# A four-layer float32 network on one core: zeros, heads and masks of tile 0 placed anew among three engines, and another order and halves in the last tile

## The chip, the cores and the metric

One core of a Trainium2 chip. Its engines run side by side and are tied only by semaphores: TensorE (PE; PEld is its weight load), VectorE (DVE), ScalarE (ACT), GpSimd (POOL) and SyncE (SP), which issues the transfers. The metric is the device time of one execution in microseconds, the median over runs.

## The reference

A batch of 2 × 2048 tokens of 128 features goes through four layers, each followed by adding its input and normalising over the features:

```python
x = _layernorm(x + _L0_attn_ref(...))   # linear attention, 16 heads of 8, chunks of 128 tokens
x = _layernorm(x + _L0_ffn_ref(...))    # int8 product, one scale for the whole activation
x = _layernorm(x + _L1_attn_ref(...))   # a gated recurrence over the 2048 tokens of a row
x = _layernorm(x + _L1_ffn_ref(...))    # 8 experts, the best 2 weighted, and a shared one

# attention, per chunk, with phi = elu + 1 on q and k
A = jnp.einsum('bhid,bhjd->bhij', q, k) * mask
num = jnp.einsum('bhij,bhjd->bhid', A, v) + jnp.einsum('bhid,bhde->bhie', q, S)
den = jnp.sum(A, axis=-1) + jnp.einsum('bhid,bhd->bhi', q, z) + EPS
S = S + jnp.einsum('bhjd,bhje->bhde', k, v)

# the last layer
h = jax.nn.silu(jnp.einsum('tc,ech->eth', xf, W1)) * jnp.einsum('tc,ech->eth', xf, W2)
y = jnp.einsum('eth,ehc,te->tc', h, W3, w)
```

## The kernel before

The tokens are cut into 8 tiles (NT) of 512, each of four subtiles or chunks of 128. A first stage runs attention over all tiles, then one scale for all activations is found, and a second stage runs the other three layers, in which the tiles overlap: while tile t is in the last layer (`moe_tile`), t+1 and t+2 are in the layers before it. Nothing is scheduled by a planner: each engine has its own program, written out by hand, and waits on semaphores. So the order of an engine's work is the order in which its block's functions are called.

Precision: a float32 product is made of three products of a high and a low part (`product3`), so most operands need a high part (a copy to another type) and a low part (a subtraction). `xT_hi`, `xT_lo` are those of the transposed input, `hid_hi`, `hid_lo` those of the last layer's hidden block.

The start. For tile 0, TensorE turns x, projects v, q and k, turns k and spreads three rows of parameters over the partitions (`rows_spread`, copied by ACT in `rows_out` to `rows_bc`). The scores of a chunk multiply qT by `k_heads`, four copies of kT, in which `in_quad` keeps one quarter of the features each; POOL makes them in `split_heads`. The scores are masked by VectorE (`mask`) with `causal_half`, four spans copied from `causal` (`causal_spans`). `v_own` holds v with zeros around each head's own columns: POOL clears it and sets its ones (`attention_zeros`, once for each of two buffers p), ACT copies v's parts into it (`own_values`, sixteen copies a tile), and `attend` multiplies it by the masked scores. `key_values` multiplies `k_tok` and `k_first` by v, and `keep_values` stores the result.

The last layer has 14 blocks (NJ) a tile: `up` makes gate and hidden products of a block three blocks ahead of `down`, which sums into the bank of y. Between them ACT makes the silu (`block_silu`), VectorE the products (`block_product`), ACT the high part (`block_high`) and POOL the low part (`block_low`; VectorE that of the very last block). After the tile, y is copied to `yT`, turned back, added to the input (`finish`), and normalised into `x4` (`finish_stats`, `norm_std`, `finish_norm`), in the midst of the next tile's blocks. `norm_at_once(k, t)` picks a shorter form for some tiles: VectorE makes the variance, POOL only the power, and VectorE and ACT share the four subtiles. SP stores each finished tile.

In the last tile, the norm of the tile before it stands in POOL's program at block 8 and in ACT's at blocks 10 and 11:

```python
if j in (10, 11) and begun:
    finish_norm(t - 1, j - 10)
```

## Time and profile before

| what | value |
|---|---|
| median of 3 runs | 545.37 us (544.9 to 546.18) |
| the profiled execution | 545.77 us, its span 544.0 us |
| busy of the span | PE 91%, PEld 73%, DVE 73%, ACT 60%, POOL 57% |
| mean granted clock of TensorE | 0.978 |
| the chain that ended last | PE 47%, DVE 17%, issue 13%, POOL 10%, ACT 9% |

Shares are means over stages with different limits. The chain goes back from the last instruction, at each step to what released it. A granted clock of 1 stands for 2.4 GHz, one of 0.5 for 1.2 GHz. Times in the rows below count from the start of the span.

### The profile page before, as it was taken

What the parts mean: (1) busy time and instruction counts of PE and PEld (TensorE: products, weight loads), DVE (VectorE), ACT (ScalarE), POOL (GpSimd) and SP (SyncE); (2) the same over time, 40 slices, a digit from 0 to 9 for tenths busy, and PEclk for the clock granted to TensorE, in tenths of its full rate; (3) what the DMA queues carried; (4) which work ended last, traced back from release to release, by engine and by line L of the source; (5) the groups of instructions that cost most, each with busy time, mean ns of one, the idle gap of its engine ahead of it and who ended that gap; (6) DMA issues with size and microseconds to landing.
All of it is one profiled execution on the core that took longest, in us unless ns stands there. A gap on an engine that the chain in (4) does not pass through costs nothing.

```text
span 544.0 us, 12688 instructions
## 1 busy us (share of the span) xinstructions
PE 492.6 (91%) x4293; PEld 395.6 (73%) x4293; DVE 395.2 (73%) x1100; ACT 325.0 (60%) x713; POOL 307.7 (57%) x416
## 2 busy tenths in 40 slices
PE   4899999999999697889999999999999999999993
PEld 3688888888887465667877677777677777777781
DVE  2276587686687776766887887887887887787673
ACT  3654765765762334357657657757757756756543
POOL 6744464364374113267576576676676667567562
PEclk9699999999999899989999999999999999999998
DMA  5610000000000000000000000000000000000001
GB/s 142 146 43 2 20 22 3 22 22 3 2 4 2 1 1 2 1 1 0 2 1 2 19 1 1 21 1 1 19 2 1 21 0 2 20 1 15 6 0 39
DMA packets 15061, 8.36 MB, mean 15 GB/s; under 512 B 1587, under 2 KB 14998, under 8 KB 14998
## 3 DMA queue, kind: packets, MB, share of 16 engines
q1 hardware_dynamic: 14998, 7.56, 5.2%
q8 instruction: 34, 0.56, 0.4%
q14 instruction: 29, 0.24, 0.2%
HBM read 5.46 MB, written 2.10 MB: 14 GB/s over the span
## 4 chain that ended last, share of the span: by engine, by line
PE 47%; DVE 17%; issue 13%; POOL 10%; ACT 9%; POOLq 1%; DVEq 0%; DMA 0%; SPq 0%; ACTq 0%
PE bank L1478 7%; PE bank0to L1553 5%; POOL hid_lo L970 5%; PE bank L1570 4%; PE bank L1595 4%; PE bank0to L1482 4%; PE bank0to L1486 4%; PE bank0to L1483 4%; PE bank L1482 3%; PE bank L1486 3%; PE bank L1483 3%; ACT x L581 3%; POOL rstd L929 3%; ACT hid_hi L693 2%; DVE cell L1279 2%
## 5 line engine op out<-in xcount | busy, mean ns | idle before, releaser
L970 POOL TENSOR_TENSOR hid_lo<-hid,hid_hi 128x512 fp32r<-128x512 f32 (+1 forms) x111 | 143.9, 1297 | 99.2 <-ACT hid_hi L693 95.4
L1401 DVE TENSOR_TENSOR gu<-bank0to,w_bc 128x512 f32<-128x512 f32 x88 | 60.7, 690 | 35.3 <-PE bank0to L1486 33.5
L1482 PE MATMUL bank0to<-x3T_hi,w_hi 128*128 128x512 f32 (+1 forms) x192 | 78.9, 411 | 0.0
L1486 PE MATMUL bank0to<-x3T_lo,w_hi 128*128 128x512 f32 (+1 forms) x192 | 76.4, 398 | 0.0
L1483 PE MATMUL bank0to<-x3T_hi,w_lo 128*128 128x512 f32 (+1 forms) x192 | 76.2, 397 | 0.0
L693 ACT ACTIVATE hid_hi<-hid 128x512 fp32r<-128x512 f32 (+1 forms) x112 | 70.0, 625 | 6.4 <-DVE hid L1409 6.0
L1068 DVE TENSOR_TENSOR scores<-bank0to,causal_half 128x768 f32<-128x768 f32 x32 | 30.6, 957 | 41.7 <-PE bank0to L1553 41.5
L1405 DVE TENSOR_TENSOR hid<-gu,bank0to 128x512 f32<-128x512 f32 x64 | 44.0, 688 | 21.4 <-ACT bank0to L682 19.8
L682 ACT ACTIVATE bank0to<-bank0to 128x512 f32<-128x512 f32 x64 | 37.6, 588 | 31.0 <-PE bank0to L1486 30.9
L1482 PE MATMUL bank<-hid_hi,w_hi 128*128 128x512 f32 (+1 forms) x112 | 45.1, 402 | 0.3 <-ACT hid_hi L693 0.3
L1486 PE MATMUL bank<-hid_lo,w_hi 128*128 128x512 f32 (+1 forms) x112 | 44.6, 398 | 0.7 <-POOL hid_lo L970 0.7
L1483 PE MATMUL bank<-hid_hi,w_lo 128*128 128x512 f32 (+1 forms) x112 | 44.5, 397 | 0.0
L1486 PEld LDWEIGHTS bank0to<-x3T_lo,w_hi 128*128 128x128 f32 (+1 forms) x192 | 36.1, 188 | 9.2 <-DVE x3T_lo L1331 0.3
L511 ACT ACTIVATE v_own<-v_tok 32x128 f32<-32x128 f32 x128 | 40.7, 318 | 3.0
L1483 PEld LDWEIGHTS bank0to<-x3T_hi,w_lo 128*128 128x128 f32 (+1 forms) x192 | 36.2, 189 | 7.5
L1482 PEld LDWEIGHTS bank0to<-x3T_hi,w_hi 128*128 128x128 f32 (+1 forms) x192 | 36.1, 188 | 7.4
L1553 PE MATMUL bank0to<-qT,k_heads 32*128 32x64 f32 (+1 forms) x1024 | 35.8, 277 | 1.6 <-issue 1.6
L1553 PEld LDWEIGHTS bank0to<-qT,k_heads 32*128 32x128 f32 x1024 | 32.3, 190 | 6.7 <-issue 3.7
L929 POOL TENSOR_TENSOR rstd<-var_eps,minus_half 128x4 f32<-128x4 f32 x28 | 31.5, 1125 | 4.5 <-POOL minus L926 0.5
L1595 PE MATMUL bank<-scores,v_own 128*36 128x64 f32 (+1 forms) x1024 | 30.0, 213 | 0.0
L1595 PEld LDWEIGHTS bank<-scores,v_own 128*36 128x36 f32 x1024 | 26.5, 117 | 4.7 <-issue 0.3
L839 POOL TENSOR_SCALAR a_var<-a_mv 128x4 f32<-128x4 f32 x7 | 1.4, 197 | 47.0 <-DVE a_mv L1122 47.0
(230 smaller groups left out, 1183.6 us busy)
## 6 DMA issues: line engine op xcount, KB each, us to landing
x_cur<-in_L_attn_x_dram SPq DMA_DIRECT2D x8, 256.0 KB, 2.8
out_dram<-x SPq DMA_DIRECT2D x8, 256.0 KB, 2.3
w_ff<-in_L_ffn_W_dram SPq DMA_DIRECT2D x2, 704.0 KB, 6.0
w_ff<-in_L_ffn_W_dram SPq DMA_DIRECT2D x8, 88.0 KB, 4.9
w_ff<-in_L_ffn_Ws_dram SPq DMA_DIRECT2D x2, 176.0 KB, 6.6
w_nat<-in_L_attn_W_dram SPq DMA_DIRECT2D x1, 256.0 KB, 3.4
w_raw<-in_L_ffn_weight_int_dram SPq DMA_DIRECT2D x1, 128.0 KB, 4.4
w_ff<-in_L_ffn_Ws_dram SPq DMA_DIRECT2D x1, 128.0 KB, 4.9
```

The source lines that it names most:

```text
L511: nc.scalar.activation(v_own[p][32 * r:32 * r + 32, :, QUADS * b:QUADS * (b + 1), r, 0:D], v_tok[p][32 * b:32 * b + 32, :, r::4, 0:D], ACT ...
L693: nc.scalar.activation(hid_hi[b][0:m], hid[b][0:m], ACT.Copy).then_inc(s["hi_ready"], 1)
L929: nc.gpsimd.tensor_tensor(rstd[k][:], var_eps[k][:], minus_half[:], ALU.pow).then_inc(rs_r[k], 1)
L970: nc.gpsimd.tensor_tensor(hid_lo[b][0:m], hid[b][0:m], hid_hi[b][0:m].bitcast(F32), ALU.subtract)\
L1401: nc.vector.tensor_tensor(gu[j % 2][:], ps_u[j % 2][:], w_bc[p][:], ALU.mult)\
L1405: nc.vector.tensor_tensor(hid[b][:], gu[j % 2][:], ps_g[j % 3][:], ALU.mult)\
L1478: return nc.tensor.transpose(dst, src, ident[0:src.shape[0], 0:src.shape[0]])
L1482: nc.tensor.matmul(o, w1, x_hi, start=first, stop=False)
L1483: nc.tensor.matmul(o, w0, x_hi, start=False, stop=False)
L1486: return nc.tensor.matmul(o, w1, x_lo, start=False, stop=last)
L1553: ins = nc.tensor.matmul(ps_scores[:, g, at:at + span], k_heads[p][rows, 4 * n + b, :, :].rearrange("p r j -> p (r j)"), qT[p][rows, end - ...
L1595: ins = nc.tensor.matmul(ps_numT[rows, end - size:end], v_own[p][:, n, QUADS * b + g, :, :].rearrange("p r d -> p (r d)"), scores[:, g, at ...
```

## The change

At the start: POOL no longer makes xT_lo of tile 0; VectorE does, right behind the weights' low part. POOL clears the state first and then the zeros of both buffers, all ahead of the heads; it makes two of tile 0's four heads and VectorE the other two (`first_heads`). VectorE copies the spans of the mask ahead of q, and masks chunk 0 before it keeps its values. ACT makes half of tile 0's `own_values` ahead of the copies of k and `rows_out` behind them, and TensorE's wait for `rows_bc` moves from ahead of the first scores into `sums_turned(0)`.

At the end: tile 6 gets the shorter form of the output norm as well, with POOL's part at block 6 of tile 7, VectorE's at blocks 5 and 7, ACT's at block 8. The last `up` stands one place ahead. After the last block the copy of y, the turn, the sum, the statistics, the power, the norm and the store are done in two halves of two subtiles each.

```diff
         def norm_at_once(k, t):
-            return t == (NT - 1 if k == 3 else 0)
+            return t >= NT - 2 if k == 3 else t == 0
...
@@ SP
-            for t in range(0, NT):
+            for t in range(NT - 1):
                 store(t)
-            sp.wait_ge(s["out_stored"], 16 * NT)
+            sp.wait_ge(s["x4_ready"], SUB * (NT - 1) + 2)
+            sp.dma_start(out_tiles[NT - 1, :, 0:2, :], x4[:, 0:2, :]).then_inc(s["out_stored"], 16)
+            sp.wait_ge(s["out_shift"], 4)
+            sp.dma_start(out_tiles[NT - 1, :, 2:4, :], x4[:, 2:4, :]).then_inc(s["out_stored"], 16)
+            sp.wait_ge(s["out_stored"], 16 * (NT + 1))
...
@@ ACT
             front_k(0)
+            for b in range(2):
+                own_values(0, 0, b)
             front_ktok(0, 0)
-            rows_out()
-            for b in range(4):
+            for b in range(2, 4):
                 own_values(0, 0, b)
+            rows_out()
...
+            def last_sums_out():
+                act.wait_ge(s["down_ps"], NJ * NT)
+                act.wait_ge(s["y_ps"], NT - 1)
+                for half in range(2):
+                    tok = slice(2 * P * half, 2 * P * (half + 1))
+                    nc.scalar.activation(yT[:, tok], ps_y[:, tok], ACT.Copy).then_inc(s["yT_ready"], 1)
+
+            def last_normed():
+                act.wait_ge(s["out_stored"], 16 * (NT - 1))
+                act.wait_ge(s["out_shift"], 1)
+                for n in (0, 1):
+                    normed(n)
...
-                    if j in (10, 11) and begun:
+                    if last and j == 8:
+                        finish_norm(t - 1, 0)
+                    elif j in (10, 11) and begun and not last:
                         finish_norm(t - 1, j - 10)
...
@@ POOL
-            x_low(0)
             def attention_zeros(p):
...
-            attention_zeros(0)
             nc.gpsimd.memset(state[:], 0.0).then_inc(s["state_zero"], 1)
...
+            attention_zeros(0)
+            attention_zeros(1)
...
-                for r in range(4):
+                for r in range(4) if t else (2, 3):
                     nc.gpsimd.tensor_scalar(k_heads[p][:, :, r, :], kT[p][:].rearrange("p (q j) -> p q j", j=32),
...
             split_heads(0, 0)
-            attention_zeros(1)
             x_low(1)
...
-                    if j == 8 and not (isinstance(t, int) and t == 0):
+                    if j == (6 if last else 8) and not (isinstance(t, int) and t == 0):
                         norm_std(3, t - 1, LN_EPS)
...
-            norm_std(3, NT - 1, LN_EPS)
+            for half in range(2):
+                pool.wait_ge(ve_r[3], 2 * NT - 1 + half)
+                part = slice(2 * half, 2 * half + 2)
+                nc.gpsimd.tensor_tensor(rstd[3][:, part], var_eps[3][:, part], minus_half[:, part], ALU.pow)\
+                  .then_inc(s["out_rstd"], 1)
...
@@ DVE
+            def first_heads():
+                dve.wait_ge(s["k_ready"], 1)
+                for r in range(2):
+                    nc.vector.tensor_scalar(k_heads[0][:, :, r, :], kT[0][:].rearrange("p (q j) -> p q j", j=32),
+                                            in_quad[:, r:r + 1], None, ALU.mult).then_inc(s["kheads_p"], 1)
...
             split_turned(0)
+            dve.wait_ge(s["xThi_ready"], 1)
+            nc.vector.tensor_tensor(xT_lo[:], xT[:], xT_hi[:].bitcast(F32), ALU.subtract).then_inc(s["xTlo_ready"], 1)
+            dve.wait_ge(s["quad_ready"], 1)
+            causal_spans()
             front_q(0, 0)
             front_k(0, 0)
-            causal_spans()
+            first_heads()
             parameters()
+            mask(0)
             keep_values(0)
-            mask(0)
...
+            def last_half(p, half):
+                subs = (2 * half, 2 * half + 1)
+                part = slice(2 * half, 2 * half + 2)
+                dve.wait_ge(s["y_ps"], NT + half)
+                dve.wait_ge(nm_r[3], SUB * (NT - 1))
+                nc.vector.tensor_tensor(y_moe[:, part, :],
+                                        (ps_a, ps_b)[half][:].rearrange("p (s e) -> p s e", s=SUB)[:, part, :],
+                                        x3[p][:, part, :], ALU.add).then_inc(s["ymoe_ready"], 1)
...
+                for n in subs:
+                    nc.vector.bn_stats(stats[3][:, n, :], y_moe[:, n, :]).then_inc(st_r[3], 1)
...
+                nc.vector.tensor_scalar(var_eps[3][:, part], mv[3][:, part, 1], LN_EPS, None, ALU.add).then_inc(ve_r[3], 1)
...
+                    if last and j == 7:
+                        finish_half(t - 1)
...
             last_low()
-            finish(NT - 1, 1)
-            finish_stats(NT - 1)
+            last_half(1, 0)
+            last_half(1, 1)
+            out_shift(0)
+            out_shift(1)
+            last_normed()
...
@@ PE
             def sums_turned(c):
                 pe.wait_ge(s["numT_ready"], c + 1)
+                if c == 0:
+                    pe.wait_ge(s["rows_bc_ready"], 1)
...
             rows_spread()
-            pe.wait_ge(s["rows_bc_ready"], 1)
...
-                    if more:
+                    if more and not (last and nj == NJ - 1):
                         up(nt, np_, nj)
+                    if last and nj == NJ - 2:
+                        up(t, p, NJ - 1)
...
-            finish(NT - 1)
+            last_turned()
```

On POOL, the start of the program from the last constants to the heads of tile 0, before:

```order
L789 AFFINE_SELECT causal<-causal 32x64 x4
L796 TENSOR_TENSOR xT_lo<-xT,xT_hi 128x512
L801 MEMSET k_first 128x512
L802 MEMSET v_own 128x2304
L805 MEMSET v_own 32x64 x4
L809 MEMSET state 128x768
L810 MEMSET carry 128x1
L811 MEMSET keep 128x4
L812 MEMSET kv_own 128x512
L814 MEMSET keep 128x1
L831 TENSOR_SCALAR k_heads<-kT,in_quad 128x16x32 x4
```

The same place of the changed kernel:

```order
L831 MEMSET state 128x768
L832 MEMSET carry 128x1
L833 MEMSET keep 128x4
L834 MEMSET kv_own 128x512
L836 MEMSET keep 128x1
L824 MEMSET k_first 128x512
L825 MEMSET v_own 128x2304
L828 MEMSET v_own 32x64 x4
...
L855 TENSOR_SCALAR k_heads<-kT,in_quad 128x16x32 x2
L820 TENSOR_TENSOR xT_lo<-xT,xT_hi 128x512
```

The subtraction for xT_lo of tile 0 is gone (the one that is left is tile 1's), the second buffer's three memset groups, which the line of dots stands for, have come ahead of the heads, and two heads of four are left.

On DVE, the same stretch, from the low part of the weights to the first chunk's mask, before:

```order
L1021 TENSOR_TENSOR wT_lo<-wT,wT_hi 128x512
L1039 TENSOR_SCALAR exp_q<-exp_q 128x512
L1044 SCALAR_TENSOR_TENSOR qT<-bank,exp_q 128x512
L1049 TENSOR_SCALAR exp_k<-exp_k 128x512
L1054 SCALAR_TENSOR_TENSOR kT<-bank,exp_k 128x512
L1061 COPY causal_half<-causal 128x64
...
L1030 TENSOR_SCALAR gate_bh<-gate_b 128x3
L1078 TENSOR_TENSOR kv_own<-bank,head_of 128x4x36 x2
L1068 TENSOR_TENSOR scores<-bank0to,causal_half 128x768
```

And in the changed kernel:

```order
L1048 TENSOR_TENSOR wT_lo<-wT,wT_hi 128x512
L1221 TENSOR_TENSOR xT_lo<-xT,xT_hi 128x512
L1095 COPY causal_half<-causal 128x64
...
L1066 TENSOR_SCALAR exp_q<-exp_q 128x512
L1071 SCALAR_TENSOR_TENSOR qT<-bank,exp_q 128x512
L1076 TENSOR_SCALAR exp_k<-exp_k 128x512
L1081 SCALAR_TENSOR_TENSOR kT<-bank,exp_k 128x512
L1088 TENSOR_SCALAR k_heads<-kT,in_quad 128x16x32 x2
L1057 TENSOR_SCALAR gate_bh<-gate_b 128x3
L1102 TENSOR_TENSOR scores<-bank0to,causal_half 128x768
L1112 TENSOR_TENSOR kv_own<-bank,head_of 128x4x36 x2
```

xT_lo and the four span copies stand ahead of q, two heads stand behind kT, and the mask has changed places with the kept values.

On ACT, the end of the program, in which `bank` and `bank0to` are the gates of a block and hid_hi the high part of one, before:

```order
L682 ACTIVATE bank0to<-bank0to 128x512
L693 ACTIVATE hid_hi<-hid 128x512
L581 ACTIVATE x<-y_moe,shift,rstd 128x128 x2
L682 ACTIVATE bank0to<-bank0to 128x512
L693 ACTIVATE hid_hi<-hid 128x512
L581 ACTIVATE x<-y_moe,shift,rstd 128x128 x2
L693 ACTIVATE hid_hi<-hid 128x512
L698 ACTIVATE yT<-bank 128x512
L707 ACTIVATE x<-y_moe,shift,rstd 128x128 x2
```

And in the changed kernel:

```order
L707 ACTIVATE x<-y_moe,shift,rstd 128x128 x2
L688 ACTIVATE bank<-bank 128x512
L699 ACTIVATE hid_hi<-hid 128x512
L688 ACTIVATE bank0to<-bank0to 128x512
L699 ACTIVATE hid_hi<-hid 128x512
L688 ACTIVATE bank0to<-bank0to 128x512
L699 ACTIVATE hid_hi<-hid 128x512 x2
L715 ACTIVATE yT<-bank 128x256 x2
L707 ACTIVATE x<-y_moe,shift,rstd 128x128 x2
```

Two of tile 6's four norms are left on ACT and stand ahead of the silu of block 11; between the silu of the last block and the high parts stands nothing more, and the copy of y is in halves.

## Rows read from the trace of the kernel before

**Rows 1.** Timeline of PE, first 36 us: start us, us, what, [idle before <-releaser].

```profile
14.31 0.63 PE L1478 MATMUL bank<-ident,kT 128*128 128x128 f32 x4 [2.19 <-DVE kT L1054]
14.87 1.64 PE L1498 MATMUL bank<-rows,ones_row 1*128 1x384 f32 x2
18.13 1.93 PE L1553 MATMUL bank0to<-qT,k_heads 32*128 32x64 f32 x32 [1.61 <-issue]
...
26.19 1.09 PE L1553 MATMUL bank0to<-qT,k_heads 32*128 32x64 f32 x32
```

**Rows 2.** Busy time by stretch: PE, PEld, DVE, ACT, POOL, PEclk, DMA share, GB/s.

```profile
10.00:12.00 2.00, 2.00 (x6) 1.32 (x5) 0.04 (x1) 1.10 (x2) 1.99 (x2) 1.00 0.77 175
...
24.00:25.00 1.00, 1.00 (x17) 0.94 (x14) 0.00 (x0) 0.00 (x0) 1.00 (x2) 0.50 0.07 16
25.00:26.00 1.00, 1.00 (x11) 1.00 (x10) 0.00 (x0) 0.39 (x1) 1.00 (x1) 0.95 0.00 0
```

**Rows 3.** Timeline of POOL, first 36 us.

```profile
3.96 1.15 POOL L789 TENSOR_SCALAR_AFFINE_SELECT causal<-causal 32x64 f32<-32x64 f32 x4
...
9.51 0.53 POOL L801 MEMSET k_first<- 128x512 f32 x1
...
12.04 1.55 POOL L805 MEMSET v_own<- 32x64 f32 x4
13.65 0.74 POOL L809 MEMSET state<- 128x768 f32 x1
...
15.21 2.72 POOL L831 TENSOR_SCALAR k_heads<-kT,in_quad 128x512 f32<-128x512 f32 x4
...
20.41 0.99 POOL L805 MEMSET v_own<- 32x64 f32 x4
```

**Rows 4.** Timelines of DVE and ACT, first 36 us.

```profile
11.96 0.43 DVE L1039 TENSOR_SCALAR exp_q<-exp_q 128x512 f32<-128x512 f32 x1 [3.95 <-ACT exp_q L484]
...
14.09 0.93 DVE L1061 COPY causal_half<-causal 128x64 f32<-128x64 f32 x4
...
16.94 5.45 ACT L511 ACTIVATE v_own<-v_tok 32x128 f32<-32x128 f32 x16
...
25.35 0.39 ACT L524 ACTIVATE numT<-bank 100x256 f32<-100x256 f32 x1 [1.85 <-PE bank L1570]
```

**Rows 5.** Timeline of PE, last 40 us.

```profile
528.57 0.39 PE L1482 MATMUL bank<-hid_hi,w_hi 128*128 128x512 f32 x1
...
530.66 0.39 PE L1482 MATMUL bank<-hid_hi,w_hi 128*128 128x512 f32 x1
...
532.69 0.50 PE L1482 MATMUL bank<-hid_hi,w_hi 128*128 128x512 f32 x1 [0.25 <-ACT hid_hi L693]
...
534.14 0.50 PE L1486 MATMUL bank<-hid_lo,w_hi 128*128 128x512 f32 x1 [0.72 <-POOL hid_lo L970]
...
534.94 0.49 PE L1486 MATMUL bank<-hid_lo,w_hi 128*128 128x512 f32 x1
```

**Rows 6.** Timeline of ACT, last 40 us.

```profile
530.72 0.88 ACT L581 ACTIVATE x<-y_moe,shift,rstd 128x128 f32<-128x128 f32 x2 [1.54 <-POOL shift L932]
...
535.47 0.60 ACT L698 ACTIVATE yT<-bank 128x512 f32<-128x512 f32 x1 [1.53 <-PE bank L1486]
540.33 0.88 ACT L707 ACTIVATE x<-y_moe,shift,rstd 128x128 f32<-128x128 f32 x2 [4.27 <-DVE shift L1236]
```

**Rows 7.** Timeline of DVE, last 40 us.

```profile
536.81 0.69 DVE L1425 TENSOR_TENSOR y_moe<-bank,x 128x512 f32<-128x512 f32 x1 [1.93 <-PE bank L1478]
...
540.27 0.60 DVE L1240 TENSOR_SCALAR x<-y_moe,rstd,shift 128x128 f32<-128x128 f32 x2
```

**Rows 8.** POOL's powers: the last tile's (timeline), and the tile last_rstd: ns min/median/max.

```profile
539.03 1.01 POOL L919 TENSOR_TENSOR rstd<-var_eps,minus_half 128x4 f32<-128x4 f32 x1 [4.95 <-DVE var_eps L1232]
...
L911 POOL TENSOR_TENSOR last_rstd<-last_var,minus_half x4: 550/592/772, 176.7 to 188.5; 128x1 f32<-128x1 f32 x4
```

**Rows 9.** The page's transfers: count, KB each, median us from issue to landing.

```profile
out_dram<-x SPq DMA_DIRECT2D x8, 256.0 KB, 2.3
```

More of the change, by code:

```diff
@@ L309, in build_program @@
             "one_set v_ones state_zero ff_pad_zero w_tr w_tr_copied w8_cast w8T_ready rows_bc_ps rows_bc_ready "
-            "gate_bh_ready quad_ready router_hi router_ready ff_hi ff_split quad_zero "
-            "qquad_ready wT_hi_ready wT_split xThi_ready xTlo_ready xT_ps xT_ready q_ps expq_ready expq_min "
+            "gate_bh_ready quad_ready router_hi router_ready ff_hi ff_split out_rstd out_shift "
+            "wT_hi_ready wT_split xThi_ready xTlo_ready xT_ps xT_ready q_ps expq_ready expq_min "
             "q_ready k_ps expk_ready expk_min k_ready v_ps v_ready ktok_ps ktok_ready kfirst_zero kheads_p "
@@ L565, in _ @@
             front_k(0)
+            for b in range(2):
+                own_values(0, 0, b)
             front_ktok(0, 0)
+            for b in range(2, 4):
+                own_values(0, 0, b)
             rows_out()
-            for b in range(4):
-                own_values(0, 0, b)
             front_x(1)
@@ L698, in finish, with normed @@
                 nc.scalar.activation(yT[:], ps_y[:], ACT.Copy).then_inc(s["yT_ready"], 1)
+            def normed(n):
+                nc.scalar.activation(x4[:, n, :], y_moe[:, n, :], ACT.Identity, bias=shift[3][:, n:n + 1],
+                                     scale=rstd[3][:, n:n + 1]).then_inc(nm_r[3], 1)
+            def last_sums_out():
[9 more added lines that the diff above has]
+                    normed(n)
             def finish_norm(t, half):
@@ L706, in finish_norm @@
                     for n in (0, 1):
-                        nc.scalar.activation(x4[:, n, :], y_moe[:, n, :], ACT.Identity, bias=shift[3][:, n:n + 1],
-                                             scale=rstd[3][:, n:n + 1]).then_inc(nm_r[3], 1)
+                        normed(n)
                     return
@@ L756, in _ @@
             moe_tile(NT - 1, 1, last=True)
-            finish(NT - 1)
-            finish_norm(NT - 1, 0)
-            finish_norm(NT - 1, 1)
+            last_sums_out()
+            last_normed()
         @block.gpsimd
@@ L1231, in norm_var @@
                 dve.wait_ge(nm_r[k], SUB * t)
-                nc.vector.tensor_scalar(var_eps[k][:], mv[k][:, :, 1], eps, None, ALU.add).then_inc(ve_r[k], 1)
+                nc.vector.tensor_scalar(var_eps[k][:], mv[k][:, :, 1], eps, None, ALU.add)\
+                  .then_inc(ve_r[k], 2 if k == 3 else 1)
             def norm(k, t, dst, src, subs=range(SUB)):
@@ L1470, in _ @@
             last_low()
-            finish(NT - 1, 1)
-            finish_stats(NT - 1)
+            last_half(1, 0)
+            last_half(1, 1)
+            out_shift(0)
+            out_shift(1)
+            last_normed()
         @block.tensor
@@ L1818, in finish, with last_turned @@
                 ins.then_inc(s["y_ps"], 1)
+            def last_turned():
+                pe.wait_ge(s["wT_ready"], NT)
+                for half in range(2):
+                    pe.wait_ge(s["yT_ready"], NT + half)
+                    pe.wait_ge(s["ymoe_ready"], NT - 1)
+                    for n in (2 * half, 2 * half + 1):
+                        ins = turn((ps_a, ps_b)[half][:, P * n:P * n + P], yT[:, P * n:P * n + P])
+                    ins.then_inc(s["y_ps"], 1)
             def moe_tile(t, p, last=False):
```

23 lines of the change are left out of this document (20 added, 3 removed).

## The prediction

> **What bounds the kernel now.** I read the chain of waits first: TensorE holds nearly half of it and is busy in nearly every slice of the page, so the middle is TensorE's, and a placement on other engines can pay only where TensorE stands idle. I then read the timeline of TensorE for such places. There are two stretches: the first 25 us and the last 15 us.
>
> At the start TensorE idles twice [rows 1]. Of these gaps, 2.19 us waits for kT of tile 0, and 1.61 us lies ahead of the first scores at 18.13. The release of the second is not named, but the scores wait for four slices of k_heads, and POOL's four end at 15.21 + 2.72 = 17.93 [rows 3], 0.20 us before. POOL comes to them late since zeros stand in front. From 18.13 on I see no idle bracket on TensorE's rows; the second scores follow at 26.19. So what is gained at 18.13 is carried on, counted in the clock that TensorE then has. The windows give the granted clock as 0.50 until 25 us and 0.95 in the slice after: it returns at about 25.1 [rows 2], which is 6.9 us after the gap. What this costs is read from the same 32 score products: 1.93 us at 1.2 GHz and 1.09 us at 2.4 GHz [rows 1], a ratio of 1.77.
>
> At the end TensorE runs nine products in 2.09 us (528.57 to 530.66, so 0.232 each), and then waits: the last four blocks' twelve products should take 12 × 0.232 = 2.79 us and a tail of 0.16 (0.39 − 0.23), that is until 533.6, but they end at 534.94 + 0.49 = 535.43 [rows 5]. The waits are for hid_hi and hid_lo, and behind them stands ACT, which does half of tile 6's output norm at 530.72, in 0.88 us, just ahead of the last block's silu [rows 6]. After TensorE comes a serial tail, in which each engine works alone: ACT's copy at 535.47, VectorE's y_moe at 536.81, POOL's power at 539.03, the two norms until 541.21, and the store [rows 6 to 9].
>
> **The start, part by part.** POOL's zeros of the state take 15.21 − 13.65 = 1.56, those of one buffer pair 13.65 − 9.51 = 4.14 [rows 3]. Now all of them stand before the heads and x_low(0) is gone: 3.96 + 1.15 = 5.11, and 1.56 + 4.14 + 4.14 behind it, is 14.95. The second pair was quicker: its four corner memsets took 0.99 and not 1.55, so 14.4 is the other end. Two heads of four take 2.72 / 2 = 1.36: POOL is done at 15.8 to 16.3, and the scores can follow 0.2 later, 16.0 to 16.5.
>
> VectorE's two heads start behind kT, at about 14.3. This form, a product with a scalar of each partition in 32-element pieces, is not in the trace on VectorE; the nearest rows are a TENSOR_SCALAR of that size at 0.43 [rows 4] and a TENSOR_TENSOR at 0.69 [rows 7]. Either way they are done by 15.7. TensorE itself is in the product that spreads the rows until 14.87 + 1.64 = 16.51 [rows 1]; its wait for ACT's copy of that product is moved to sums_turned, far behind. So I put the first scores at **16.5**, 1.6 earlier.
>
> The moved work has cover. xT_lo (0.69, by the TENSOR_TENSOR row) and the span copies (0.93) now lie on VectorE in the 3.95 us that it waits for exp_q [rows 4]; without that cover q would wait up to 1.6. I count no gain from xT_lo, as TensorE was busy all of 10 to 12 us [rows 2]. ACT's sixteen copies of v_own take 5.45 [rows 4]; eight (2.73) now run in the gap ahead of the k_tok copies. They start before kT is ready, so they end by 17.0, and k_tok, two copies of 0.60 (the price of 512 columns [rows 6]), by 18.2, in front of the key products at 16.5 + 1.93 = 18.4. The other eight end by 20.9, and rows_bc right after, for which TensorE's sums_turned(0) and POOL's keep_residual now wait, both behind the tile's first chunk; before, they ended at 22.39, so all that follows them keeps its place relative to the scores.
>
> Then the clock. If it returned at 25.1 as before, the 1.6 us would be work at 2.4 GHz: 1.6 / 1.77 = 0.9 gained. If it returned 6.9 us after the gap that is then the last one, which ends at 14.31, it would be at 21.2: TensorE has done 4.7 of the 6.9 us of slow work, the rest takes 2.2 / 1.77 = 1.25, and it is 25.1 − 22.5 = 2.6 ahead. I take 22, nearer the second end, as the order of the work ahead of the rise is the same with one gap less: 25.1 − 22 − 1.4 / 1.77 gives **2.3**.
>
> One rule speaks against the heads in two parts. VectorE and POOL work on them side by side. The trace has a sign of what that may do: the same four corner memsets took 1.55 while VectorE worked and 0.99 while it waited [rows 3]. The Trainium skill (SBUF — State Buffer, Who interferes with whom) says that a tensor_scalar of VectorE in a two-port mode takes the port pair that POOL needs, for the whole instruction, and that the second to come waits until the first is done. The rows agree in direction, and it is the third rival below.
>
> **The end, part by part.** Tile 6's norm moves from blocks 8, 10 and 11 to blocks 6 to 8 of tile 7; POOL does one power in place of four small steps around one, VectorE gains a variance step, a shift and two norms, ACT loses two of four. ACT's wait for that shift has the silu of block 11 behind it, and hid of block 11 waits for that; but up runs three blocks ahead of down, so up to 0.9 us (ACT's two norms [rows 6]) is hidden there and costs as much where the lead is gone. The last up stands ahead of down of block 9, so its products end at 528.57 + 6 × 0.232 + 0.16 = 530.1. Two VectorE products (0.69 each), ACT's copy (0.60) and VectorE's subtraction (0.69) bring the last hid_lo to 532.9, with small waits 533.1; TensorE wants it at 530.66 + 11 × 0.232 = 533.2. That fits with 0.1 to spare, so TensorE ends at 533.6: **1.8** gained. Were it 0.5 late, 1.3.
>
> The tail in halves: before, 541.21 − 535.47 = 5.74, of which 0.60 copy, 0.74 to y_moe, 2.22 to the power, 1.01 power, 0.23 to the norms. Now a copy of 256 columns (0.39, as numT [rows 4]), about 0.45 to the first y_moe, then two half chains on VectorE. A half chain is 1.11 if it halves fully and 2.22 if it doesn't at all; I take 1.3, near the first, as its parts are eight per-subtile steps split four and four and one wide one. The power of two columns lies between 0.55 for one and 1.01 for four [rows 8]: 0.70. With 0.08 to start it, 0.23 to the norms and 0.60 for VectorE's two [rows 7]: 0.39 + 0.45 + 2.6 + 0.08 + 0.70 + 0.23 + 0.60 = 5.05. ACT's norms of the first half are done before. **0.7** gained, between 0 and 1.05. The second store issues when its half is done and lands as before (2.3 [rows 9]); I count nothing for its smaller size.
>
> The Trainium skill (DMA: Bandwidth & Descriptors, Anatomy of one DMA) puts a fixed 2.0 us on each transfer, so that halving 256 KB saves only the transport; by its fit that would be 0.3, an estimate. It leaves the sum as it is.
>
> **Sum.** 2.3 + 1.8 + 0.7 = 4.8 from 545.77, the profiled execution, is 541.0; from the median of the runs, 545.37, it would be 540.6. I forecast **540.9**.
>
> **Rivals.**
> 1. The clock comes back no sooner than before, at 25.1. The one rise that the profile shows is at a time, and nothing in it shows what it counts from. The start gives 0.9, the sum 3.4: 542.3. The Trainium skill (TensorE: Matmul & The Clock Gate, What's actually happening) says that the gate's observation does not begin anew with the kernel, so the point of the rise shifts from run to run; that speaks for a spread between this case and the forecast.
> 2. The end does not do what it says: POOL's or ACT's part of the last two blocks is still late, TensorE's waits stay, and only the halves pay. For it: the reserve is 0.1 us. Against: each step has a row. 2.3 + 0.7 = 3.0: 542.6.
> 3. POOL's heads stand until VectorE's are done at 15.7, end at 17.0, and the scores start at 17.2. With the clock as forecast the start gives 25.1 − 22 − 2.1 / 1.77 = 1.9: 541.3; with the clock as in rival 1 it gives 0.5: 542.7.
> 4. The first scores wait for something other than k_heads, as the unnamed release would allow; then only the end pays, 2.5: 543.2. Against: the 0.20 us between the heads and them.
> 5. Slower: with the order on TensorE anew the clock stays at 1.2 GHz longer. Each us of delay past 25.1 costs 1 − 1/1.77 = 0.44; the start's 0.9 and the end's 2.5 are used up at 25.1 + 3.4 / 0.44 = 32.8 us, and 1.1 lost at 35.3. Against it: the only low stretch ends 6.9 us after a gap, and there is a gap less now.
>
> **Chances.** Forecast 0.62, with 539.8 to 541.9 as its own range; rival 1 0.17; rival 2 0.07; rival 3 0.08; rival 4 0.03; rival 5 0.03. The range from 539.6 to 543.0 takes in the first four and leaves out rivals 4 and 5 and the edges. 0.2% is 1.1 us, about what a measurement of this kernel can tell from no change. Faster by more than that: 0.93. Within: 0.04, from rivals 4 and 5 in part. Slower: 0.03.
>
> **What the changed profile would show.** First scores at 16.3 to 16.6 with TensorE's gap ahead of them gone, VectorE's two heads at 0.4 to 0.7 each; the granted clock back between 21 and 23 us; the second scores at about 23.5 to 24. At the end no idle bracket on the last twelve products, ACT's norm of tile 6 two blocks before its old place, 5.0 from ACT's first yT copy to the last norm. I would be wrong if the clock's return moved differently, or if the last hid_lo came later than TensorE.

## The result, and the profile after

The changed kernel takes **542.93 us** (median of 6 runs, 542.71 to 543.42) against 545.75 us (544.64 to 546.25) for the kernel before on the same chips: a ratio of 0.9954 [0.9944, 0.9964], by which it is 2.5 us faster where the forecast said 4.5 to 4.8. The profiled execution took 542.71 us, its span is 541.0 us instead of 544.0, and the mean granted clock 0.977 instead of 0.978.

**The start.** The timeline of TensorE, which answers to [rows 1]:

```profile
15.09 1.08 PE L1558 MATMUL bank<-ident,kT 128*128 128x128 f32 x4 [3.13 <-DVE kT L1081]
16.10 1.64 PE L1578 MATMUL bank<-rows,ones_row 1*128 1x384 f32 x2
16.97 2.32 PE L1633 MATMUL bank0to<-qT,k_heads 32*128 32x64 f32 x32
...
25.70 1.09 PE L1633 MATMUL bank0to<-qT,k_heads 32*128 32x64 f32 x32
```

The gap ahead of the scores is gone, as forecast. But the gap ahead of it, for kT, has grown from 2.19 to 3.13 us, and the turn of k is now the first work at 1.2 GHz (1.08 us, before 0.63). The scores end at 16.97 + 2.32 = 19.29 instead of 20.06, 0.77 earlier, and the second scores begin only 0.49 earlier. A window, with the columns of [rows 2], shows the clock:

```profile
24.00:25.00 1.00, 1.00 (x7) 1.00 (x7) 0.00 (x0) 0.36 (x1) 1.00 (x1) 0.53 0.00 0
```

It returns at about 24.9 (0.53 in the slice that ends at 25), where before it was 25.1 and the forecast 22. It falls at about 14.7 (0.85 granted in 14:15), and before at 14.86 (0.93): not sooner to speak of, but the turn of k now stands behind the fall. What made kT late stands in the timelines of POOL and of VectorE:

```profile
10.85 2.03 POOL L825 MEMSET v_own<- 128x2304 f32 x1
...
15.23 1.64 POOL L855 TENSOR_SCALAR k_heads<-kT,in_quad 128x512 f32<-128x512 f32 x2 [0.86 <-DVE kT L1081]
```

```profile
11.88 1.27 DVE L1066 TENSOR_SCALAR exp_q<-exp_q 128x512 f32<-128x512 f32 x1 [2.31 <-ACT exp_q L488]
...
14.25 0.69 DVE L1081 SCALAR_TENSOR_TENSOR kT<-bank,exp_k 128x512 f32<-128x512 f32 x1
14.98 1.33 DVE L1088 TENSOR_SCALAR k_heads<-kT,in_quad 128x512 f32<-128x512 f32 x2
```

VectorE's minimum over exp_q comes at 11.88, on time (before 11.96), but takes 1.27 us instead of 0.43 [rows 4]. It comes in the midst of POOL's long memset of the second v_own buffer, and ends 0.27 after that memset does (13.15 and 12.88). Before, the second buffer was cleared behind the heads. kT follows at 14.25 instead of 13.48.

**The end.** The timeline of TensorE, which answers to [rows 5]:

```profile
527.99 0.39 PE L1562 MATMUL bank0to<-x3T_hi,w_hi 128*128 128x512 f32 x1
...
532.17 0.50 PE L1566 MATMUL bank<-hid_lo,w_hi 128*128 128x512 f32 x1
...
532.97 0.50 PE L1566 MATMUL bank<-hid_lo,w_hi 128*128 128x512 f32 x1
```

The product at 527.99 is as far from the end of TensorE's program as the one at 528.57 was: the kernel comes here 0.58 ahead. The end at 533.47 is 1.96 ahead of 535.43, so TensorE's end gave 1.96 − 0.58 = 1.4. The forecast end, less the same 0.58, would be 533.03; the missing 0.44 is two short waits ahead of the hid_lo products of the last two blocks. ACT and POOL, which answer to [rows 6] and [rows 8]:

```profile
526.23 0.88 ACT L707 ACTIVATE x<-y_moe,shift,rstd 128x128 f32<-128x128 f32 x2 [1.57 <-DVE shift L1275]
527.02 0.58 ACT L688 ACTIVATE bank<-bank 128x512 f32<-128x512 f32 x1
...
533.51 0.66 ACT L715 ACTIVATE yT<-bank 128x256 f32<-128x256 f32 x2 [1.81 <-PE bank L1566]
537.23 0.88 ACT L707 ACTIVATE x<-y_moe,shift,rstd 128x128 f32<-128x128 f32 x2 [3.06 <-DVE shift L1500]
```

```profile
528.32 3.80 POOL L993 TENSOR_TENSOR hid_lo<-hid,hid_hi 128x512 fp32r<-128x512 f32 x3 [2.19 <-ACT hid_hi L699]
535.88 0.70 POOL L1033 TENSOR_TENSOR rstd<-var_eps,minus_half 128x2 f32<-128x2 f32 x1 [3.77 <-DVE var_eps L1495]
```

ACT's norm of tile 6 waits 1.57 for its shift with block 11's silu behind it. So POOL stands idle for 2.19 us and then makes three low parts in a row until 532.12, each 1.27; the last block's low part on VectorE follows those.

VectorE, which answers to [rows 7], shows the halves:

```profile
534.44 0.42 DVE L1484 TENSOR_TENSOR y_moe<-bank,x 128x256 f32<-128x256 f32 x1 [1.53 <-PE bank L1558]
...
535.71 0.42 DVE L1484 TENSOR_TENSOR y_moe<-bank,x 128x256 f32<-128x256 f32 x1
...
538.16 0.60 DVE L1508 TENSOR_SCALAR x<-y_moe,rstd,shift 128x128 f32<-128x128 f32 x2
```

A half chain lasts 535.71 − 534.44 = 1.27 (forecast 1.3), and from the first yT copy to the last norm it is 538.76 − 533.51 = 5.25 (forecast 5.05, before 5.74). The page's transfers have a new line beside that of the other seven stores (2.3):

```profile
out_dram<-x SPq DMA_DIRECT2D x2, 128.0 KB, 1.8
```

The last store lands 0.5 sooner [rows 9]. From TensorE's last product to the end of the span it is 541.0 − 533.47 = 7.53, before 544.0 − 535.43 = 8.57: 1.04 gained.

So of 3.0 us of span, 0.58 was won ahead of the last tile's end, 1.4 at TensorE's end and 1.04 in the tail.

### The profile page after: what moved, and what is told of

Same layout as the page of the kernel before. It is cut to its first block and busy times, and to the rows that moved or that the text cites. A ratio compares the mean times of both kernels' runs of the same rounds, so it can differ in the third digit from the quotient of the medians.

```text
span 541.0 us, 12686 instructions
## 1 busy us (share of the span) xinstructions
PE 492.3 (91%) x4293; PEld 396.5 (73%) x4293; DVE 400.4 (74%) x1110; ACT 323.8 (60%) x712; POOL 304.4 (56%) x411
## 5 line engine op out<-in xcount | busy, mean ns | idle before, releaser
L952 POOL TENSOR_TENSOR rstd<-var_eps,minus_half 128x4 f32<-128x4 f32 x27 | 30.4, 1127 | 4.0
```

## The experiments

The theory behind them: the start's gain is lost because POOL's long memset holds VectorE, which makes kT late, so that the turn of k falls into the slow stretch and the stretch doesn't get shorter. The main rivals: the work moved ahead of q on VectorE (xT_lo, the spans) makes kT late; or the clock's return alone decides, whatever happens to kT. All ratios are to the kernel before on the same chip, with 95% intervals.

| kernel | median us | ratio | span |
|---|---|---|---|
| e1: changed, second zeros behind the heads | 541.90 | 0.9930 [0.9918, 0.9943] | 540.5 |
| e2: before + start part only | 545.48 | 0.9999 [0.9990, 1.0008] | 543.2 |
| e3: before + end part only | 543.75 | 0.9963 [0.9949, 0.9977] | 542.0 |
| e4: changed + nine unread products | 541.10 | 0.9921 [0.9908, 0.9934] | 540.2 |
| e5: e1 and e4 together | 539.51 | 0.9902 [0.9882, 0.9923] | 537.8 |
| e6: changed, end of the last tile whole | 544.09 | 0.9974 [0.9962, 0.9986] | 543.1 |
| e7: before + nine unread products | 545.14 | 0.9993 [0.9976, 1.0010] | 545.5 |
| e8: changed, last up in its old place | 542.99 | 0.9957 [0.9941, 0.9972] | 541.5 |
| e9: e5, ACT's waits moved | 540.02 | 0.9893 [0.9880, 0.9906] | 538.1 |
| e10: before + start, second zeros behind | 544.51 | 0.9977 [0.9965, 0.9990] | 543.1 |

**The parts alone.** e2 is the kernel before with every edit of the start, e3 the kernel before with every edit of the last tile; their cores:

```diff
 # e2, to before: the start's hunks of the change, and none of the end's
-            x_low(0)
+            attention_zeros(0)
+            attention_zeros(1)
...
+            first_heads()
 # e3, to before: the end's hunks, and none of the start's
+            return t >= NT - 2 if k == 3 else t == 0
...
+            last_sums_out()
+            last_normed()
```

> The kernel before with the start of the change alone (zeros, xT_lo, heads, spans, mask, own values, the wait for rows_bc); the last tile as before. By the two traces the work of the last stage lies 0.58 us earlier in the changed kernel, so 0.4 to 0.8 us less than before. The prediction's step for the start had 2.3.

> The kernel before with the end of the change alone (tile 6's norm, the last up, the halves); the start as before. By the two traces 2.4 us of the 3.0 of the span come from there: 2.2 to 2.7 us less than before. The prediction's steps for the end had 1.8 + 0.7 = 2.5. If start and end do not add up to the whole, they act on one another.

The start alone gives nothing that can be measured, where 0.4 to 0.8 was expected (its exp_q takes 1.28, its first scores stand at 16.97, its second at 25.75), and the end alone gives 2.0 us, a little under the expected 2.2. The changed kernel is little more than its end.

**Taking the block away.** e1:

```diff
             attention_zeros(0)
-            attention_zeros(1)
...
             split_heads(0, 0)
+            attention_zeros(1)
             x_low(1)
```

> The changed kernel with the zeros of the second buffer back behind POOL's two heads of tile 0; all else stays. Theory A: VectorE's minimum of exp_q took 1.27 us instead of 0.43 in the changed kernel because POOL's long memset of the second v_own buffer was in progress when it came (10.85 to 12.88), so kT was 0.8 us late and with it all of TensorE's start. A expects exp_q at 0.43 again, kT done at 14.0 to 14.2, TensorE's turn of k at 14.2 to 14.3, the first scores at 16.2 to 16.5, and 0.4 to 0.9 us less in total than the changed kernel (542.0 to 542.5 beside 542.9). Theory B: the minimum is slow for another reason (the span copies and the subtraction put ahead of it on VectorE, or the transfers of that time); B expects it at 1.2 to 1.3 again and the time unchanged within 0.3. Theory C: the start's gain is lost to the clock alone, which returns at the same time of about 25 us; C expects the scores earlier, the clock back at 24.8 to 25.1, and the second scores no more than 0.5 us earlier.

VectorE and then TensorE of e1:

```profile
11.84 0.43 DVE L1066 TENSOR_SCALAR exp_q<-exp_q 128x512 f32<-128x512 f32 x1 [2.27 <-ACT exp_q L488]
```

```profile
14.20 0.63 PE L1558 MATMUL bank<-ident,kT 128*128 128x128 f32 x4 [2.21 <-DVE kT L1081]
...
16.08 1.92 PE L1633 MATMUL bank0to<-qT,k_heads 32*128 32x64 f32 x32
...
23.52 1.09 PE L1633 MATMUL bank0to<-qT,k_heads 32*128 32x64 f32 x32
```

The minimum takes 0.43 again, with xT_lo and the spans still ahead of it: the memset is the cause of the slow minimum, and the rival with the moved work falls. The first scores come at 16.08, the clock is back at about 21.7, and the second scores start 26.19 − 23.52 = 2.67 ahead. The kernel is 1.0 us faster than the changed one by the medians and 1.3 by the ratios, not the 2.2 that the second scores gained. Where the rest goes is seen on TensorE before the last layer's ramp, of before and then of e1:

```profile
208.20 0.66 PE L1478 MATMUL bank<-ident,x 128*128 128x128 f32 x4 [1.75 <-ACT x L581]
208.61 2.12 PE L1679 MATMUL bank0to<-w_hi,wT_hi 128*128 128x512 f32 x8
210.57 0.60 PE L1478 MATMUL bank<-ident,c_norm 128*128 128x128 f32 x4
```

```profile
205.98 1.11 PE L1558 MATMUL bank<-ident,x 128*128 128x128 f32 x4 [1.74 <-ACT x L587]
206.75 3.31 PE L1760 MATMUL bank0to<-w_hi,wT_hi 128*128 128x512 f32 x8
209.90 0.60 PE L1558 MATMUL bank<-ident,c_norm 128*128 128x128 f32 x4
```

Both wait 1.75 for ACT's x. In e1 the clock is low behind that wait, and the lead of 2.22 is 0.67 at the end of these rows: 1.55 is given back. The windows of before and of e1 say the same (granted clock 1.00 and 0.66):

```profile
205.00:208.00 3.00, 1.09 (x8) 0.86 (x8) 2.37 (x12) 1.51 (x4) 1.81 (x3) 1.00 0.03 5
```

```profile
205.00:208.00 3.00, 2.02 (x7) 1.83 (x8) 2.40 (x8) 2.52 (x6) 1.02 (x1) 0.66 0.00 0
```

e10 is e2 with the same edit, to weigh the start without the block and without the end:

```diff
 # to e2
-            attention_zeros(1)
...
             split_heads(0, 0)
+            attention_zeros(1)
```

> The kernel before with the start of the change alone, but the second buffer's zeros behind POOL's heads; the last tile as before. The start alone with those zeros ahead gave nothing (545.5 beside 545.7). Theory A: the zeros ahead of the heads cost by blocking the minimum of exp_q, and the rest of the start is worth something: exp_q at 0.43, scores at 16.1, 1.0 to 1.8 us under the kernel before. If the start has no worth (what it gains ahead of the scores is lost behind them), 0 to 0.4 under.

1.2 us, where e2 gave 0. Its second scores stand at 23.53, and it too loses 1.5 at 205 to 211.

**Taking the slow stretch away.** e4 puts work into TensorE's wait for kT; nothing reads its result:

```diff
             project_k(0)
+            for _ in range(9):
+                nc.tensor.matmul(pb[3][:], wT_hi[:, 0, :], xT_hi[:], start=True, stop=True)
             k_transposed(0, 0)
```

> The changed kernel with nine products of 512 columns whose result nobody reads, in TensorE's gap between the projection of k and the turn of k (12.0 to 15.1). Theory C (the start's gain is lost to the clock, which falls after that gap and returns only at about 25 us): the clock then does not fall at 14.8 or returns sooner, the 32 products of the first scores take about 1.1 and not 1.9 us, the second scores come at 22.5 to 24 instead of 25.7, and the total is 1.5 to 3 us less than the changed kernel. Theory A alone (kT late by the memset): the time stays within 0.5 us, as kT is late all the same. If the fill delays the turn of k, it starts after 15.1.

```profile
15.13 0.63 PE L1558 MATMUL bank<-ident,kT 128*128 128x128 f32 x4 [1.29 <-DVE kT L1081]
15.69 0.91 PE L1578 MATMUL bank<-rows,ones_row 1*128 1x384 f32 x2
17.00 1.36 PE L1633 MATMUL bank0to<-qT,k_heads 32*128 32x64 f32 x32 [0.41 <-issue]
...
23.50 1.09 PE L1633 MATMUL bank0to<-qT,k_heads 32*128 32x64 f32 x32
```

exp_q still takes 1.39 and the scores stand where the changed kernel has them, yet the second scores come 2.2 sooner, at 23.50. The turn of k and the rows run at 2.4 GHz; the granted clock is 0.84 in the slice 17:18, 0.50 from 18 to 21 and 0.95 in 21:22. The kernel is 1.8 us faster than the changed one. So more than half of the loss can be had back with kT as late as before the fill, by the clock alone. In e1, 0.89 of the 2.18 at the second scores is their earlier start, and the rest is a shorter slow stretch. How much of that rest the memset causes is not shown: e6, further down, has the changed kernel's start and a short stretch all the same. e5 has both edits (those of e1 and of e4):

```diff
 # to e1
+            for _ in range(9):
+                nc.tensor.matmul(pb[3][:], wT_hi[:, 0, :], xT_hi[:], start=True, stop=True)
```

> The changed kernel with both edits of the last two experiments: the second buffer's zeros behind the heads, and nine unread products in TensorE's gap ahead of the turn of k. If the two losses are separate (kT late by the memset, and work at 1.2 GHz), kT is done at 14.1, the scores start at 15.9 to 16.3 and run in 1.1 to 1.4 us, and the time lies 0.4 to 1.2 us under each alone: 540.0 to 540.8. If they are one (the zeros behind the heads pay only since the clock returned sooner in those runs), the time is that of the fill alone, 541.1 within 0.4.

```profile
16.08 1.09 PE L1633 MATMUL bank0to<-qT,k_heads 32*128 32x64 f32 x32 [0.41 <-issue]
...
21.77 1.09 PE L1633 MATMUL bank0to<-qT,k_heads 32*128 32x64 f32 x32
```

No slow stretch is left at the start, the second scores are 4.42 ahead, and the kernel takes 539.51 us, 5.3 us less than before by the ratio and 3.4 less than the changed kernel by the medians. e7 puts the same fill into the kernel before:

```diff
 # to before
+            for _ in range(9):
+                nc.tensor.matmul(pb[3][:], wT_hi[:, 0, :], xT_hi[:], start=True, stop=True)
```

> The kernel before with nothing changed but nine unread products in TensorE's gap ahead of the turn of k. It tells what the low clock at the start costs without the change. The scores still wait for POOL's heads at 17.9. If the low clock costs by itself, the first scores take 1.1 to 1.4 us and the time is 1.0 to 2.0 us under the kernel before; if the clock falls in the second gap (16.5 to 18.1) all the same, 0 to 0.5.

```profile
17.86 1.09 PE L1553 MATMUL bank0to<-qT,k_heads 32*128 32x64 f32 x32 [1.60 <-ACT rows_bc L456]
```

By the median nothing is gained, but its twelve runs spread from 542.72 to 547.94, and the profile is of one at 547.29. In that one the second gap, which the change removes, is still there, and three shorter waits of 0.80, 0.40 and 0.15 follow from 20.5 on; the first scores take 1.09, the second start 0.84 ahead of before at 25.35, but the clock falls at about 23.6, and by 42 us the kernel is 1.51 behind. So the fill alone moves the slow stretch here; what it does in the faster runs was not profiled. (The row names rows_bc as what ended the gap. But ACT's copy to it ends at 16.91 and POOL's four heads at 17.65, 0.21 ahead of the scores; in e1 the heads end at 14.33 + 1.64 = 15.97, the scores start at 16.08, and rows_bc is copied only at 19.05. So the scores waited for the heads, and rival 4 falls.)

**The end's pieces.** e6 undoes the halves, e8 the place of the last up:

```diff
 # e6, to the changed kernel
-            last_sums_out()
-            last_normed()
+            finish(NT - 1)
+            finish_norm(NT - 1, 0)
+            finish_norm(NT - 1, 1)
 # and the same on POOL, DVE, PE and SP
 # e8, to the changed kernel
-                    if more and not (last and nj == NJ - 1):
+                    if more:
...
-                    if last and nj == NJ - 2:
-                        up(t, p, NJ - 1)
```

> The changed kernel with the end of the last tile whole again: one copy of y, one turn, one sum, one power, one store; tile 6's norm and the last up stay in their new places. The prediction's term for the halves had 0.7 and nothing for the store. By the trace of the changed kernel, 5.25 us pass from the copy of y to the last norm where 5.74 did before, and the last store lands 1.8 after its issue and not 2.3: 0.9 to 1.1 us more than the changed kernel. If the halves cost VectorE as much as they hide, 0 to 0.4 more.

> The changed kernel with the last block's up back in its old place, behind down of block 9. The prediction held that with up one place ahead the last hid_lo comes just in time. With it back, the last up ends 0.70 us later, so the last hid_lo comes 0.7 later and TensorE waits for it: 0.5 to 0.8 us more than the changed kernel, with an idle bracket of that size on the last products. If the norm's new place alone makes the end dense, 0 to 0.2 more.

Without the halves 1.1 us of the end is gone (0.9974 against 0.9954). In the trace the tail from TensorE's last product is then 9.0 us instead of 7.53, and a little longer than before's 8.57, since ACT's last norm starts 0.66 behind POOL's power there (539.47 and 538.81) and 0.29 before. The last up's place gives nothing: 542.99 and 542.93.

e9 is e5 with two of ACT's waits moved off the path: ACT's norm of tile 6 behind the silu of block 11, and rows_out behind the next tile's front:

```diff
 # to e5
-            rows_out()
             front_x(1)
+            rows_out()
...
-                    if last and j == 8:
-                        finish_norm(t - 1, 0)
...
                         block_high(t, p, NJ - 1)
+                    if last and j == 8:
+                        finish_norm(t - 1, 0)
```

> The kernel of the experiment with both edits at the start (zeros behind the heads, nine unread products in the gap), with two places on ACT moved: at the start the copy to rows_bc stands behind tile 1's two copies of xT, for which TensorE waited 0.53 us; at block 8 of the last tile the two norms of tile 6 stand behind block 11's silu and block 10's high part, which they delayed by some 1.6 us, so that POOL had three low parts in one row and TensorE waited 0.22 us for the second last. If both waits were the last to end there: no idle bracket ahead of project_v(1), the last twelve products dense but for 0 to 0.1, and 0.4 to 0.8 us less than 539.5 in like clock. If another wait stands right behind: 0 to 0.3 less. The clock shifts single runs by more than that, so the traces decide.

TensorE of e9, the two last low products and the turn:

```profile
529.47 0.39 PE L1566 MATMUL bank<-hid_lo,w_hi 128*128 128x512 f32 x1
...
530.17 0.44 PE L1566 MATMUL bank<-hid_lo,w_hi 128*128 128x512 f32 x1
```

The twelve products are dense now (0.70 from block to block), so ACT's norm was what held them. At the start the move of rows_out took the wait of 0.53 away and still gave nothing: the second scores stand at 21.75, in e5 at 21.77. By the time e9 can't be told from e5 (ratios 0.9893 and 0.9902, with intervals that overlap): it came to the last tile's end 0.8 us later, as the next table shows.

**Where a lead is kept or lost.** VectorE's masks of two chunks, POOL's gates of the recurrence (f_gate) of the first two tiles and VectorE's y_moe of tile 6, each as its start in the profile of before minus that in the other (us; the start before stands in the heading). The last column is the span's gain less the lead at 515, that is what the last tile's end gave.

| kernel | 42 | 163 | 202 | 213 | 515 | end |
|---|---|---|---|---|---|---|
| changed | 0.49 | 0.16 | 0.16 | 0.19 | 0.59 | 2.4 |
| e2, start | 0.44 | 0.23 | 0.23 | 0.25 | 0.77 | 0.0 |
| e3, end | 1.09 | 1.11 | 1.06 | −0.50 | −0.44 | 2.4 |
| e1 | 2.67 | 2.40 | 2.20 | 0.67 | 1.11 | 2.4 |
| e10 | 2.65 | 2.25 | 2.19 | 0.65 | 0.87 | 0.0 |
| e6 | 1.62 | 1.36 | 1.35 | −0.19 | −0.01 | 0.9 |
| e8 | −0.03 | −0.23 | −0.32 | −0.31 | 0.22 | 2.3 |
| e7 | −1.51 | −1.34 | −1.85 | −1.83 | −1.54 | 0.0 |
| e4 | 2.57 | 2.29 | 2.65 | 1.18 | 1.41 | 2.4 |
| e5 | 4.41 | 4.15 | 3.54 | 3.56 | 3.85 | 2.4 |
| e9 | 4.44 | 4.11 | 2.79 | 2.81 | 3.07 | 2.8 |

The end gives 2.3 to 2.4 whatever stands before it, 2.8 when dense and 0.9 without the halves. What varies is the lead, and the clock moves it at three places: the first 25 us, 176 to 198, and the ramp at 205 to 211. The changed kernel, e6 and e8 have the same program at the start, and leads at 42 of 0.49, 1.62 and −0.03. Between the changed kernel and e6 the difference is the clock. VectorE and TensorE of e6:

```profile
11.71 1.48 DVE L1059 TENSOR_SCALAR exp_q<-exp_q 128x512 f32<-128x512 f32 x1 [2.10 <-ACT exp_q L484]
```

```profile
24.57 1.09 PE L1624 MATMUL bank0to<-qT,k_heads 32*128 32x64 f32 x32
```

The minimum is held here too (1.48), but the clock falls at 16.02 and not at 14.70, so the turn of k still runs at 2.4 GHz, and it is back at 22.86. In e8 it is a second meeting of the same two engines. VectorE and POOL:

```profile
6.94 2.34 DVE L1046 CAST wT_hi<-wT 128x512 fp32r<-128x512 f32 x1 [4.13 <-ACT wT L454]
```

```profile
6.98 2.02 POOL L825 MEMSET v_own<- 128x2304 f32 x1
```

VectorE's cast of the weights comes at the same moment as POOL's first long memset, which the change also moved to the front, and ends 0.28 behind it. In the changed kernel's profile the cast came 0.12 ahead, took 0.46, and the memset took 2.30. So in e8 kT ends 0.5 later, and the first and the second scores stand 0.5 later too. e3 is the sharpest case of the clock, as its program is that of before up to the last tile. Its windows at the start:

```profile
15.00:16.00 1.00, 0.87 (x3) 0.25 (x2) 0.16 (x1) 0.93 (x2) 1.00 (x2) 1.00 1.12 363
16.00:17.00 1.00, 0.00 (x0) 0.00 (x0) 0.00 (x0) 0.98 (x4) 1.00 (x3) 0.54 1.20 269
...
22.00:23.00 1.00, 1.00 (x11) 0.73 (x12) 0.82 (x2) 1.00 (x2) 0.00 (x0) 0.55 0.00 0
```

and those of before for the same slices:

```profile
15.00:16.00 1.00, 1.00 (x2) 0.37 (x2) 0.18 (x2) 1.00 (x2) 0.89 (x3) 0.50 1.11 373
16.00:17.00 1.00, 0.52 (x1) 0.00 (x0) 0.00 (x0) 0.50 (x3) 1.00 (x2) 0.50 1.18 282
22.00:23.00 1.00, 1.00 (x7) 0.72 (x7) 1.00 (x2) 0.95 (x4) 0.00 (x0) 0.50 0.03 7
```

In e3 the clock falls at about 16.1 and is back at 22.9; in before it falls at 14.86 and is back at 25.1. So one program has both. From the fall to the return it is 6.8 us in e1 (14.82 to 21.66), e3, e6 and e10, 10.2 in before, e2 and the changed kernel (14.70 to 24.94), and 3.4 in e4 (17.68 to 21.10). Where TensorE has no wait inside the stretch (e1, e10, e6) it was short; where one reaches into it, by 0.39 us in the changed kernel (14.70 to 15.09), it was long in three profiles (before, changed, e2) and short in one (e3). At 205 to 211 it is the other way round: e1, e3, e4, e6 and e10 have a low stretch there, and before, the changed kernel, e2, e5, e7, e8 and e9 none. This place takes 1.5 us where it occurs. The third place, 176 to 198, is low in every profile, but not for as long. A window of e9, which in e5 has 0.86 and in before 1.00:

```profile
175.00:185.00 10.00, 6.47 (x54) 5.10 (x55) 7.92 (x31) 3.09 (x8) 1.32 (x2) 0.72 0.00 0
```

By slices of 1 us the clock is low here for 6.8 us in before (185.52 to 192.34), 10.2 in e5 (182.10 to 192.34), 13.7 in two parts in e9 (175.98 to 179.40 and 182.80 to 193.04) and 3.4 in e4. From 163 to 202, e5 loses 0.61 of its lead, e7, with 10.2 too, 0.51, and e9 1.32, and e4 gains 0.36; those with 6.8 there change by 0.2 at most. (One more low stretch, 3.4 us between 229 and 239, is the same in all.)

## Why the prediction missed

**TensorE's gap ahead of the scores: right that it goes, late in time.** It is gone, but the scores start at 16.97 where 16.3 to 16.6 was forecast; in e1, with kT on time, they start at 16.08.

**kT at 14.3, with the moved work under cover: wrong; this is the step that failed.** The prediction moved POOL's second zeros ahead of the heads, 14.4 to 14.95 on POOL, and priced them only by POOL's own time, which came out (they end at 12.94 + 1.43 = 14.37). It left VectorE's chain from exp_q to kT as it was. That chain now meets the memset: 0.84 more on exp_q, 0.8 on kT, and 0.94 more gap on TensorE. In time, without the meeting, the kernel is 1.0 to 1.3 us faster (e1 beside the changed kernel) and the start alone 1.2 (e10 beside e2). The Trainium skill (SBUF — State Buffer, Who interferes with whom) was cited for this pair of engines, but for the heads, where it cost little: POOL's two heads took 1.64 instead of 1.36 beside VectorE's, the scores came at 16.08 in e1 and not at rival 3's 17.2, and VectorE's two took 0.67 each, the upper end of 0.4 to 0.7. The page's rule that whoever issues first holds the pair for the whole instruction, and the other fully blocks, agrees with the trace at exp_q, which ended behind the memset, though only 0.27 behind it where it takes 0.43 alone. The place to look was each other instruction of VectorE that now ran beside POOL's moved memsets.

**The clock's return at 22: wrong in this kernel's profile, and not a fixed time of the kernel.** It came at 24.9, which is rival 1, given 0.17, and with scores that end 0.77 sooner it gives the 0.49 that the second scores show. In e1, with kT on time, the clock is back at 21.7 and the second scores are 2.67 ahead, where the prediction counted 2.3. That this number comes out is in part luck: in e6, with kT late, the clock is back at 22.86, and the rule behind the number, 6.9 us after the last gap, does not hold. It is 7.5 in e1 (from 14.20), 7.7 in e6 (from 15.12), 5.0 in e3 (from 17.89) and 9.8 in the changed kernel (from 15.09). The prediction also read the profile of before as if it had one low stretch and one rise. It has three of each: the clock falls again at 185.52 and 233.30 and returns at 192.34 and 236.72. The Trainium skill (TensorE: Matmul & The Clock Gate, What's actually happening) says that the gate's observation does not start anew with the kernel, so that the point of the change varies from run to run; e3 and before agree that it moves, 22.9 and 25.1 for the same program up to the last tile. The prediction used that as a doubt on the size, but still read one profile of before as if 25.1 were the kernel's own.

**"What is gained at 18.13 is carried on": wrong in part.** e1 and e10 lose 1.5 of their 2.7 at 205 to 211, a stretch of which the prediction said nothing; the profile of before shows no low clock there. Without the block the start is worth 1.2 (e10), not 2.3; with it 0 (e2).

**TensorE's end: right in kind, 1.4 instead of 1.8.** The term left out that POOL makes the low parts one after the other, 1.27 each. ACT's norm at block 8, which the prediction saw and took to be covered by the lead of up over down, held POOL's supply back by so much that 0.44 remained as a wait. e9 shows that it was this. (The prediction's own steps from 530.1 to the last hid_lo add up to 532.8 and not 532.9.) The last up, which the prediction counted on, did nothing (e8).

**The halves: right, 1.04 in the trace instead of 0.7.** The chain took 5.25 (forecast 5.05), so 0.5 was gained there, and 0.5 came from the store, for which the prediction counted nothing. The Trainium skill (DMA: Bandwidth & Descriptors, Anatomy of one DMA) has a fixed part of about 2.0 us for a transfer that GpSimd issues, and by its fit half the size would save 0.3, an estimate. The prediction took this for the store, which SyncE issues: the trace has 1.8 us for its 128 KB, below that fixed part, and a saving of 0.5. The measurement decides.

Together the end's two terms were forecast at 2.5 and measured 2.4, by two errors of 0.4 and 0.3 that cancel, which is luck. The miss is in the start: 2.3 was counted, and 0.58 was there at the last tile.

**What stays open.** Why the clock falls at 205 to 211 in some executions and not in others, and what sets the length of the stretch at the start and of that at 176 to 198, was not settled. In e1, e3, e6 and e10 the fall at 205 to 211 comes 191.14 to 191.16 us after the first fall, although the first lies anywhere from 14.82 to 16.08; so the moments of the falls are tied to one another there more closely than to the program; by what, no run here shows. Each kernel has one profile, so how often its runs have which stretches is not known. e1 is 1.0 us faster than the changed kernel by the medians and 0.5 by the two spans; how much of it is the clock's moment was not measured.

## What to carry to other kernels

When work is moved to an idle engine, list what the neighbouring engines execute in the time slots it moves to, not only whether the engine itself has time: a 2.0 us memset with nobody waiting for it cost 0.84 us on VectorE's critical step. A gap of TensorE costs more than its length if the clock falls behind it, so a gap is best removed together with the one next to it, or filled; here the one removed paid nothing with the block (e2) and 1.2 us without it (e10), the other filled paid nothing by the median (e7), and both with the block gone (e5) brought the second scores 4.4 us forward. And one profile shows one position of the clock's stretches: read the same program's other profiles before a time of the clock becomes a term in a sum.

## What the runs showed of the hardware

The block between VectorE and POOL has an order. In the changed kernel POOL's x_bo comes first and VectorE's minimum of the next tile second:

```profile
28.72 1.27 POOL L845 TENSOR_TENSOR x_bo<-x_cur,rows_bc 128x512 f32<-128x512 f32 x1
```

```profile
29.08 1.20 DVE L1066 TENSOR_SCALAR exp_q<-exp_q 128x512 f32<-128x512 f32 x1
```

VectorE ends 0.29 behind POOL. In the kernel before the same two met the other way round, VectorE first, and VectorE took 0.42 while POOL's took 1.46 instead of 1.27:

```profile
29.58 0.42 DVE L1039 TENSOR_SCALAR exp_q<-exp_q 128x512 f32<-128x512 f32 x1
```

```profile
29.67 1.46 POOL L821 TENSOR_TENSOR x_bo<-x_cur,rows_bc 128x512 f32<-128x512 f32 x1
```

The granted clock can stand wrong in a profile. In e8 the window 17 to 19 has it at 1.00, while the 32 score products took 2.33 us, as long as in the changed kernel at 0.50 (2.32):

```profile
17.00:19.00 2.00, 2.00 (x29) 1.60 (x28) 0.00 (x0) 1.90 (x6) 0.35 (x1) 1.00 1.25 192
```

So a kernel's mean clock (0.987 for e8, 0.977 for the changed kernel, at the same time) is no proof of a faster one; the duration of a known product is. POOL's power over two columns took 0.70, as estimated between 0.55 for one and 1.01 for four.
